# Slot and shift matmuls of a head pair issued as one group in two attention loops

### What does this kernel compute?

```python
x = x + L0_xattn(_layernorm(x), ctx, ctx, mask_SxS2, Wq, bq, Wk, bk, Wv, bv, Wo, bo)
x = x + L0_ffn(_layernorm(x), ...)                     # experts
x = x + L1_xattn(_layernorm(x), ctx, ctx, mask_S2, Wq, Wk, Wv, Wo)
...
# both attentions, H = 16 heads, D_K = 8
scores = jnp.einsum('bhqd,bhkd->bhqk', query, key_) / jnp.sqrt(D_K)
scores = jnp.where(m, NEG, scores)
attn = jax.nn.softmax(scores, axis=-1)
mh = jnp.einsum('bhqk,bhkd->bhqd', attn, value)
return mh.transpose(0, 2, 1, 3).reshape(B, -1, D_MODEL) @ Wo
```

### What does the change do?

For the first attention, and for the second attention from its pair 2 on, the six slot matmuls of a pair are no longer issued after the values of the step before; they are issued with the four shift matmuls of the same pair, half by half: three slots, two shifts, three slots, two shifts. The wait on GpSimd's shifts now stands ahead of all ten. Slots write partitions 0 to 95 of the bank and shifts partitions 96 and 97, so they use different column strips of the array. Pair 1 of the second attention and the whole fourth attention keep the old order. The arithmetic and the number of instructions are the same.

```diff
+    def joined(self, b):
+
+        return self.layer == 0 or self.layer == 1 and b >= 2
+
+    def slots_and_shifts(self, pe, b):
+
+        c, s = self.core, self.s
+        wait(pe, s["slots_cp"], b)
+        pe.wait_ge(*s["m_ready"].at(b + 1))
+        for k in range(2):
+            for n in range(PARTS):
+                pe.matmul(c.ps[7][PART_ROWS * n:PART_ROWS * n + PART_ROWS, k * S:k * S + S], c.pick[:, head_at(2 * b + k), :],
+                          c.qparts[:, n, :], start=True, stop=True, skip_group_check=True)
             for q in range(QC):
                 at = k * S + q * P
                 ins = pe.matmul(c.ps[7][SHIFT_ROW:SHIFT_ROW + SHIFT_PARTS, at:at + P], c.mparts[:, q, 2 * b + k, :], c.identb[:, :],
                                 start=True, stop=True, skip_group_check=True)
         ins.then_inc(s["m_tr"].sem, 1)
...
         self.pair_scores(pe, 0)
-        self.slots(pe, 1)
+        if not self.joined(1):
+            self.slots(pe, 1)
...
             if b + 1 < HP:
-                self.shifts(pe, b + 1)
+                if self.joined(b + 1):
+                    self.slots_and_shifts(pe, b + 1)
+                else:
+                    self.shifts(pe, b + 1)
             self.scores(pe, 2 * b + 1, 0)
             self.scores(pe, 2 * b + 1, 1)
             if more:
                 self.leading(pe, 2 * (b + lead) + 1)
             self.values_at(pe, b, 1)
-            if b + 2 < HP:
+            if b + 2 < HP and not self.joined(b + 2):
                 self.slots(pe, b + 2)
```

More of the change, by code:

```diff
@@ L393, in shifts @@
         ins.then_inc(s["m_tr"].sem, 1)
+    def joined(self, b):
[8 more added lines that the diff above has]
+                          c.qparts[:, n, :], start=True, stop=True, skip_group_check=True)
+            for q in range(QC):
+                at = k * S + q * P
+                ins = pe.matmul(c.ps[7][SHIFT_ROW:SHIFT_ROW + SHIFT_PARTS, at:at + P], c.mparts[:, q, 2 * b + k, :], c.identb[:, :],
+                                start=True, stop=True, skip_group_check=True)
+        ins.then_inc(s["m_tr"].sem, 1)
     def gpsimd(self, pool):
```

### Where does the old version spend its time?

The page is one execution under the profiler, slowest core; times in us unless marked ns, Lnnn a source line. Parts: engine busy times, 40 slices in busy tenths (PEclk is TensorE's granted clock), DMA queues, the critical chain, the costliest instruction groups (busy, mean ns, idle before and its releaser), DMA issues.

```text
span 362.5 us, 6408 instructions; the slowest of 8 cores (355.6 to 362.5 us)
## 1 busy us (share of the span) xinstructions
PE 325.5 (90%) x2386; PEld 195.8 (54%) x2386; DVE 212.8 (59%) x583; ACT 170.9 (47%) x350; POOL 81.2 (22%) x141
## 2 busy tenths in 40 slices
PE   6879998999988998999997998987789988899885
PEld 3334544333643443989974545554479954455363
DVE  4974655555358773654455677664631139986553
ACT  3114684466146884442334653534063524667351
POOL 3300101006421110200010475464146011010000
PEclk9975999999999999999999999999999999999999
DMA  7699971101777017000048000000320000000000
GB/s 164 163 167 371 282 268 31 45 2 29 167 195 292 2 31 176 1 3 0 0 123 343 2 0 2 0 2 0 122 91 3 1 0 2 0 2 3 0 2 14
DMA packets 10690, 28.08 MB, mean 77 GB/s; under 512 B 1627, under 2 KB 5284, under 8 KB 10276
## 3 DMA queue, kind: packets, MB, share of 16 engines
q1 hardware_dynamic: 10228, 26.83, 25.4%
q10 hardware_dynamic: 432, 0.85, 0.9%
HBM read 26.18 MB, written 1.44 MB: 76 GB/s over the span
## 4 chain that ended last, share of the span: by engine, by line
PE 58%; DVE 18%; issue 10%; ACT 5%; DMA 4%; POOL 4%; SPq 0%; POOLq 0%; DVEq 0%; ACTq 0%
PE ps L857 10%; PE ps L872 8%; PE ps L433 4%; DVE qfull L1375 4%; PE ps L451 3%; PE ps L432 3%; PE ps L1227 3%; PE ps L1210 3%; DVE mx L1362 3%; PE ps L416 2%; DVE junk L619 2%; PE ps L114 2%; PE ps L1108 2%; PE ps L1104 2%; DVE sc L629 2%
## 5 line engine op out<-in xcount | busy, mean ns | idle before, releaser
L619 DVE CUSTOM_DVE_ANT_0 junk<-ps,masks 128x512 bf16<-128x512 f32 x64 | 41.2, 687 | 15.0 <-PE ps L416 14.6
L576 ACT ACTIVATE pbuf<-ps 128x512 f32<-128x512 f32 x64 | 35.9, 595 | 20.5 <-PE ps L433 20.2
L857 PE MATMUL ps<-xn,weights_a 128*128 128x256 f32 x192 | 44.5, 381 | 0.8 <-ACT xn L199 0.5
L114 PE MATMUL ps<-identb 128*128 128x512 bf16 (+1 forms) x147 | 38.7, 386 | 2.5 <-DVE ps L1917 2.5
L433 PE MATMUL ps<-qs,ks 98*128 98x256 bf16 (+1 forms) x192 | 38.3, 288 | 1.1 <-ACT qs L559 0.5
L857 PEld LDWEIGHTS ps<-xn,weights_a 128*128 128x128 f32 x192 | 35.2, 190 | 5.3 <-ACT xn L199 0.6
L451 PE MATMUL ps<-pbuf,vs 128*9 128x256 f32 x384 | 27.9, 381 | 1.9 <-ACT pbuf L576 1.3
L1362 DVE TENSOR_REDUCE mx<-ps 128x1 f32<-128x512 f32 x32 | 20.6, 685 | 14.3 <-PE ps L1178 14.2
L891 ACT ACTIVATE pbuf<-ps,cols 128x256 f32<-128x256 f32 x32 | 15.1, 475 | 25.3 <-PE ps L857 23.9
L1318 ACT ACTIVATE pbuf<-ps 128x512 f32<-128x512 f32 x32 | 17.4, 595 | 19.2 <-PE ps L1210 19.2
L1350 POOL TENSOR_TENSOR sc<-pbuf 128x512 f32<-128x512 f32 x15 | 19.0, 1268 | 28.7 <-ACT pbuf L1318 27.7
(11 more groups left out here) (247 smaller groups left out, 566.4 us busy)
## 6 DMA issues: line engine op xcount, KB each, us to landing
weights_a<-in_ffn_w SPq DMA_DIRECT2D x8, 512.0 KB, 11.9
weights_a<-in_ffn_w SPq DMA_DIRECT2D x2, 2048.0 KB, 12.8
ks<-k_slots SPq DMA_DIRECT2D x9, 384.0 KB, 7.0
wide<-in_wide_w SPq DMA_DIRECT2D x1, 2048.0 KB, 23.4
weights_b<-in_ffn_w SPq DMA_DIRECT2D x4, 512.0 KB, 23.9
weights_a<-in_ffn_w1a SPq DMA_DIRECT2D x4, 512.0 KB, 7.8
weights_a<-in_ffn_w1b SPq DMA_DIRECT2D x4, 512.0 KB, 8.9
k_slots<-kparts SPq DMA_DIRECT2D x9, 128.0 KB, 2.3
```

Of the source, the lines that this page charges most:

```text
L114: pe.matmul(bank[:, 0:columns], core.identb[:, :], over(core.identb[:, :], columns // P), start=True, stop=True)
L576: act.activation(c.pT[g % 2][:, n % GROUP, 2 * hf:2 * hf + 2, :], scores, ACT.Exp).then_inc(s["exped"].sem, 1)
L619: dve.tensor_tensor_reduce(c.junk[:, k, :], c.ps[2 * (u % 2) + k][:, :], other[q], 1.0, -3.4e38, ALU.add, ALU.max, c.mx[:, q, n:n + 1]).th ...
L857: ins = pe.matmul(c.ps[i % 4][:, g * S:g * S + S], w[:, e, f * P:f * P + P], c.xnT[:, :], start=True, stop=True)
```

### How long did it take before?

| what | value |
|---|---|
| measured time, median of 3 (lowest, highest) | 362.88 us (362.59, 365.02) |
| profiled execution, slowest core (core 2) | span 362.5 us |
| spans of all cores | 355.6 to 362.5 us |
| PE (TensorE matmul) busy | 325.5 us, 90% |
| DVE (VectorE) busy | 212.8 us, 59% |
| ACT (ScalarE) busy | 170.9 us, 47% |
| POOL (GpSimd) busy | 81.2 us, 22% |

### Did it help?

Change in run time: +1.9%.

The changed kernel takes 370.41 us (median of 4, 367.61 to 371.11), against 362.74 us for the kernel before on the same chip (median of 4, 361.99 to 365.02). The ratio is 1.0188, with a 95% interval of 1.0124 to 1.0252: slower by about 2%. (The ratio is worked out from the single executions; it is not the quotient of the two medians.) Executions in which one die ran over 1% longer than the other at a lower clock, or which took over 1.5% more than the fastest of the same kernel, are left out of ratios and of the counts of cores, but not of what is called a plain median.

What follows compares the result with a forecast made beforehand. The prediction took TensorE's chain to bound the first attention and a ring through GpSimd the second: about 2.0 us saved less 0.3 lost, net 1.7, so 362.88 becomes about 361.2 us, range 359.9 to 362.7.

Steps and rivals of the forecast that it cites:

- slots and shifts of a pair run side by side: First attention's loop: six slots and four shifts issued together take about 0.22 us instead of 0.43, saving 0.21 us a pair.
- The first attention was forecast to give 2.0 us: Seven joining pairs of the first attention: 1.05 us from three early, 0.42 from two more, 0.5 from the last two.
- three early pairs taken at a lowered clock: First attention, where the granted clock is down: 0.35 us saved for each of three pairs, 1.05 us in all.
- a ring through GpSimd: Second attention's loop: leading scores, VectorE, GpSimd, shifts, next leading scores; its 3.26 us sets the period, so joining gains nothing.
- the price of 0.3 us for the joined group: Second attention: six extra weight loads make the group 0.05 us longer than 0.32 us; six pairs lose 0.3 us.
- Slots taken out of the first stretch leave a wait for GpSimd there: Second attention, from odd leading scores to shifts (2.40 us): removing slots only leaves TensorE waiting for GpSimd, with no gain.
- strips that do not overlap: Slower case, both attentions: group takes 0.43 us, second attention's six pairs carry 0.21 us more; about 363.7 us; slower by over 1%: 0.03.

### Why was the prediction wrong?

The forecast was 361.2 us with a range of 359.9 to 362.7; the kernel took 370.4. The sum of durations was nearly right in both attentions. What it lacked was the clock.

The main cause: taking the slot matmuls of pairs 2 and 3 out of their old place in the second attention left TensorE idle in steps where it already waited for VectorE, GpSimd and ScalarE, and 5.1 to 7.2 us after the first shifted scores its clock was halved in seven of eight cores, for 6.8 to 20.5 us. The eighth and slowest core (368.4 us) fell 2.9 us ahead of these scores, where the code of this attention is the old one; that its fall began there is not shown to come from the change, but it lasted 27.3 us. The other executions fit: in all four, all 32 cores had a mean clock of 0.99 or less, against 24 of 104 before. From the start of the second attention to the start of the fourth, a core at full clock takes 192.3 us in the kernel before; in the changed kernel the eight cores take 194.6 to 201.7 us. In core 1 the clock was half for 20.5 us there, and for 3.4 us once more near 253 us, and the stretch took 201.7 us, 9.4 us more. (A fall of 3.4 us near 247 us, alone in the stretch, made it 193.8 us in core 0 of the kernel before, 1.5 us more; so about 7.9 us, an estimate, belong to the 20.5 us.) With the change kept in the first attention alone no core fell in the second, that stretch was back at 192.3 us in seven of eight cores, and the ratio to the kernel before was 0.9959. With the slot matmuls of pairs 2 and 3 issued a second time in their old place, and nothing else altered, no core fell behind the first shifted scores, where seven of eight had, and the ratio to the kernel before went from 1.0188 to 1.0055 (370.4 to 365.8 us). The Trainium skill, in "TensorE: Matmul & The Clock Gate", section "What's actually happening", puts it as "the default state is throttled, and activity releases the throttle"; the traces agree in that the only thing put back was activity whose result nobody used. They differ in the way back: in core 1 TensorE was busy for 18.00 of 18.00 us from 112 us on, and its clock stayed at half until 129.7 us.

Point by point:

- The step that slots and shifts of a pair run side by side, in the time of the slots alone, held. Four shifts took 0.32 us to the next matmul, the joined ten took 0.34 us, and a full-clock step of the first attention fell from 4.17 to 3.96 us. The Trainium skill says in "TensorE: Matmul & The Clock Gate", section "Part 3: Packing small matmuls — row/col tiling", that several matmuls run at once in different tiles of the array; the shifts started 0.02 us after the slots, which agrees.
- The first attention was forecast to give 2.0 us, with three early pairs taken at a lowered clock. From its start to that of the second attention the best cores went from 88.3 to 86.9 us: 1.4 us. Cores at full clock throughout spread over 88.3 to 88.8 us before and over 86.9 to 88.9 us after. The term was too large because only one of eight cores had the lowered clock there in the profile before; with 0.21 us for each of the three early pairs the same sum gives 1.55 us. In some cores a new wait ate part of it: TensorE now reached the third pair before the key rows had landed and waited for that DMA, for 0.21, 0.25 and 1.13 us in cores 1, 0 and 2 of the changed kernel:

```profile
29.91 0.27 PE L451 MATMUL ps<-masks,identb 128*128 128x256 bf16 x1 [1.13 <-DMA ks<-k_slots]
```

- That the second attention gains nothing because its step is a ring through GpSimd was right, and the price of 0.3 us for the joined group in it was nearly right: with the waits filled the stretch from second to fourth attention took 192.7 us at full clock against 192.3 us.
- The step that failed: "Slots taken out of the first stretch leave a wait for GpSimd there" was taken as free of cost. The wait is free by the chain, but not for the clock. In the first steps of the second attention TensorE already stood idle for 0.52, 0.25 and 0.48 us within some 5 us, 1.25 us together, as the timeline of the kernel before shows; the forecast used only steps of the steady loop. With the slots of pair 2 alone taken out, the idle time there was 1.74 us and six of eight cores fell; with those of pairs 2 and 3 out, seven did.
- The way to a slower kernel that was named, strips that do not overlap, had the wrong mechanism, and its 363.7 us was far too small.

Why did the slowest core lose more than a typical one? The time is the maximum of eight. Before, fewer than one core in four had a mean clock under 0.99 (23 of 104): the profiled 362.5 us was one core that had run at half clock for 13.7 us in the first attention, beside seven of 355.6 to 361.1 us. After, the kernel had a fall in every core, and the slowest was core 6, with one in the first attention (6.8 us) and 27.3 us in the second. A fall that began ahead of the first shifted scores, as this one did, lasted 27.3 and 30.7 us in the two profiles in which the slots of pairs 2 and 3 were missing from their old place, and 17.1 to 20.5 us in the four cores of three other kernels in which they stood there. So the missing slots seem to lengthen such a fall too; six cores are too few to show it.

What stays open: with pairs 2 and 3 filled, 365.8 us is still above the 362.4 us of the first attention alone. 0.4 us are the slower ring. The rest probably lies in falls elsewhere (20 of 72 cores under a mean clock of 0.99, against 9 of 64), but the profiled execution shows only one core that fell near the second attention, ahead of its first shifted scores, and nothing here shows that the filled slots or the joined groups bring those. Falls ahead of these scores stand in the profiles of five kernels (6 of 40 cores) and not in those of three others, the kernel before among them (none of 24), though the code of this attention is the same up to there; what starts them is open too. The number of executions is small.

### What carries over to other kernels?

Before you move or remove TensorE work that fills a wait, sum its idle time over the whole stretch around, first steps included, and ask whether the clock will hold; work off the critical path may be what keeps it. Join or shorten matmuls in loops where TensorE is busy all the time (here 0.21 us a pair), and leave thin stretches as they are. And look at the granted clock of every core, since the slowest decides.

### What did the runs show of the hardware that was not expected?

- No single idle gap was long: in core 1 the three ahead of and around the fall were 0.40, 0.57 and 0.32 us, and TensorE was busy for 2.01 of the 3.00 us before 109 us. It fell all the same, at 109.2 us.
- Once at half clock, the clock came back late: from 112 to 130 us core 1 shows TensorE busy for 18.00 of 18.00 us, at a granted clock of 0.50 to 0.53. In this loop work at half speed did not bring the clock back at once.
- The same code, each core on its own batch element, falls for different lengths in different cores of one execution: 6.8 us in cores 0, 2 and 5, 20.5 us in cores 1 and 4.
